# Three rounded products for seven projection groups, and a spread of the last queries on TensorE

## The edit

Seven groups (q3 to q7, k0, k1) get their weights split, in the first batch, into a rounded part (ScalarE) and a rest (GpSimd). From the second batch's projections on, ScalarE rounds the normalised rows, VectorE forms their rest, and a group is three rounded products: twelve matmuls of 256 columns in place of four in fp32. The first batch's own projections stay in fp32. In the last batch the second tile's cross queries are not sent through DRAM: TensorE multiplies them by a shifted selection matrix ("spread"), and VectorE copies the result into q4. To make room, the output of the first window tile is written over the used queries, the held comparisons move to pT, and the context is loaded twice, once in each half of the partitions.

```diff
+SPLIT = (3, 4, 5, 6, 7, 8, 9)
+SPLIT_ORDER = [g for g in SPLIT if g >= QG] + [g for g in SPLIT if g < QG]
+EARLY_SPLIT = 2
...
+        spread = sb("spread", [P, HPT // 2, P + 2], F32R)
...
+        wq_lo = sb("wq_lo", [P, KT, len(SPLIT), 2, P], F32R)
+        wq_hi = sb("wq_hi", [P, KT, len(SPLIT), 2, P], F32R)
...
-        first_out = sb("first_out", [P, PAIRS, R, P])
-        second_out = qs[:, :, 0:NQB // TT].rearrange("p c u r s -> p c (u r s)").rearrange("p c (r n) -> p c r n", r=R)
-        window_o = [first_out[:], second_out]
+        window_o = [qs[:, :, t * NQB // TT:(t + 1) * NQB // TT].rearrange("p c u r s -> p c (u r s)")
+                    .rearrange("p c (r n) -> p c r n", r=R) for t in range(TT)]
...
+        xs_hi, xs_lo = k2p
...
# SyncE
-                for t in range(TT):
+                for t in range(TT if b + 1 < B else 1):
                     cross_queries(b, t)
...
# TensorE, rope_group
                 for half in halves:
+                    if b is not None and g in SPLIT:
+                        j = SPLIT.index(g)
+                        pe.wait_ge(s_xlo, b + 1)
+                        if b == 0:
+                            pe.wait_ge(s_wsplit, SPLIT_ORDER.index(g) + 1)
+                        for k in range(KT):
+                            pe.matmul(o[:, half, :], wq_hi[:, k, j, half, :], xs_hi[:, k, :], start=(k == 0), stop=False)
+                            pe.matmul(o[:, half, :], wq_lo[:, k, j, half, :], xs_hi[:, k, :],
+                                      start=False, stop=False)
+                        for k in range(KT):
+                            mm = pe.matmul(o[:, half, :], wq_hi[:, k, j, half, :], xs_lo[:, k, :],
+                                           start=False, stop=(k == KT - 1))
+                        continue
                     for k in range(KT):
-                        mm = pe.matmul(o[:, half, :], wqk_sb[:, k, g, half, :], xnT[:, 0, k, :],
+                        mm = pe.matmul(o[:, half, :], weights(g)[:, k, 0, half, :], xnT[:, 0, k, :],
                                        start=(k == 0), stop=(k == KT - 1))
...
# TensorE, unit_scores
-                    if j == XU0:
+                    if b == B - 1 and XU0 <= j < XU0 + 2:
+                        wait_drained(pe, f"spread{j - XU0}", b)
+                    elif j == XU0:
                         pe.wait_ge(s_q4[1], 64 * (b + 1))
...
+            def spread_queries(b, half):
+                if half == 0:
+                    pe.wait_ge(s_spread, 2)
+                    wait_drained(pe, "xq1", b)
+                claim(f"spread{half}", b)
+                o = half_banks(f"spread{half}", b)
+                for k in range(2):
+                    for part in range(2):
+                        mm = pe.matmul(o[:, k, :].rearrange("p (g n) -> p g n", g=HG),
+                                       spread[:, 2 * half + k, 1 - part:1 - part + P], q2p[b][part][:, 1],
+                                       start=(part == 0), stop=(part == 1))
+                mm.then_inc(filled(f"spread{half}", b), 1)
...
                         if i == HELD_AT:
+                            spread_queries(b, 0)
+                            spread_queries(b, 1)
                             down(HELD, 1, (0, 1))
...
# VectorE
+            def rows_rest(b):
+                dve.wait_ge(s_xhi, b + 1)
+                dve.tensor_tensor(xs_lo[:], xnT[:, 0], xs_hi[:].bitcast(F32), ALU.subtract).then_inc(s_xlo, 1)
...
                 normalise(rows[b], 1, n, 0, prior)
-                if not more:
+                if more:
+                    rows_rest(b)
+                else:
...
+                    if not more and i == 1:
+                        for half in range(2):
+                            wait_filled(dve, f"spread{half}", b)
+                            dve.tensor_copy(q4[:, 1, 2 * half:2 * half + 2].rearrange("p i g n -> p (i g n)"),
+                                            bank(f"spread{half}", b)).then_inc(drained(f"spread{half}", b), 1)
...
# GpSimd
+            def rest_of_weights(n):
+                pool.wait_ge(s_whalf, n + 1)
+                k = SPLIT.index(SPLIT_ORDER[n])
+                pool.tensor_tensor(wq_lo[:, :, k], wq_raw[:, :, k], wq_hi[:, :, k].bitcast(F32),
+                                   ALU.subtract).then_inc(s_wsplit, 1)
...
+                n = 3 * b + (3 if more else 2)
                 if b == 0:
-                    for c in range(NQB - LATE, WCHUNKS):
+                    pool.wait_ge(s_xn, TT * 2)
+                    for k in range(EARLY_SPLIT):
+                        rest_of_weights(k)
+                    split_weights(NQB - LATE)
+                inverse_root(1, n, (0,))
+                if b == 0:
+                    pool.wait_ge(s_xn, TT * 2 + 1)
+                    for c in range(NQB - LATE + 1, WCHUNKS):
                         split_weights(c)
-                n = 3 * b + (3 if more else 2)
-                inverse_root(1, n, (0,))
+                    for k in range(EARLY_SPLIT, len(SPLIT) - 1):
+                        rest_of_weights(k)
                 inverse_root(1, n, (1,))
+                if b == 0:
+                    pool.wait_ge(s_xn, TT * 2 + 2)
+                    rest_of_weights(len(SPLIT) - 1)
...
# ScalarE
+            def round_rows(b):
+                act.wait_ge(s_kx, 32 * (b + 1))
+                wait_drained(act, "ln1", b)
+                act.activation(xs_hi[:], xnT[:, 0], ACT.Copy).then_inc(s_xhi, 1)
+
+            def half_weights(n):
+                k = SPLIT.index(SPLIT_ORDER[n])
+                act.activation(wq_hi[:, :, k], wq_raw[:, :, k], ACT.Copy).then_inc(s_whalf, 1)
...
-                    elif b and more and i < NQB + 2:
+                    if b == 0 and HEAD <= i < HEAD + EARLY_SPLIT:
+                        half_weights(i - HEAD)
+                    elif b and more and NQB <= i < NQB + 2:
...
                     v_copy("v0", b, 0)
+                    round_rows(b)
+                    if b == 0:
+                        half_weights(EARLY_SPLIT)
...
                     cross_queries(b, t)
+                    if b == 0 and t == 0:
+                        for k in range(EARLY_SPLIT + 1, len(SPLIT)):
+                            half_weights(k)
```

More of the change, by code:

```diff
@@ L96 @@
 HELD = B - 2
-LAST_USES = [("up10", 1), ("wo0", 0), ("wo1", 0), ("ln20", 2), ("xq0", 1), ("late", 1), ("ln21", 0), ("xq1", 0), ("out0", 2),
-             ("out1", 2), ("ln3", 0), ("down", 1)]
+LAST_USES = [("up10", 1), ("wo0", 0), ("wo1", 0), ("ln20", 2), ("xq0", 1), ("late", 1), ("ln21", 0), ("xq1", 0), ("spread0", 0),
+             ("spread1", 2), ("out0", 2), ("out1", 2), ("ln3", 0), ("down", 1)]
 ORDER = [o for o in ORDER if o[1] != B - 1 and o[:2] != ("down", HELD)]
@@ L131, in sem @@
             return es.enter_context(nc.semaphore(name))
-        wqk_sb = sb("wqk_sb", [P, KT, RG, 2, P])
+        with nc.sbuf_tensor("wqk_sb", [P, KT, RG - len(SPLIT), 2, P], F32) as wqk_sb:
+            pass
+        spread = sb("spread", [P, HPT // 2, P + 2], F32R)
+        sb("wqk_others", [P, wqk_sb.shape[1] * wqk_sb.shape[2] * 2 * P - HPT // 2 * (P + 2)])
         wv_sb = sb("wv_sb", [P, KT, KV * HD])
+        with nc.sbuf_tensor("wq_raw", [P, KT, len(SPLIT), 2, P], F32) as wq_raw:
+            pass
+        wq_lo = sb("wq_lo", [P, KT, len(SPLIT), 2, P], F32R)
+        wq_hi = sb("wq_hi", [P, KT, len(SPLIT), 2, P], F32R)
         wo_sb = sb("wo_sb", [P, PAIRS, R, D])
         xwq_sb = sb("xwq_sb", [P, KT, D])
-        xwk_sb = sb("xwk_sb", [L, D])
-        xwv_sb = sb("xwv_sb", [L, D])
+        xwkv_sb = sb("xwkv_sb", [2 * L, D])
+        xwv_sb, xwk_sb = xwkv_sb[0:L, :], xwkv_sb[L:2 * L, :]
         xwo_sb = sb("xwo_sb", [P, HG, D])
@@ L188, in build @@
         swaps = dict(zip(SWAPPED, (prob[:, 1], prob[:, 2], prob[:, 3], pT[:, 0], pT[:, 1])))
-        ctx_sb = sb("ctx_sb", [L, S])
+        ctx_sb = sb("ctx_sb", [2 * L, S])
         k2p = [sb("k2_hi", [P, HG, S], F32R), sb("k2_lo", [P, HG, S], F32R)]
@@ L215, in build @@
         part_late = work[:, 0:2, :].bitcast(BF16).rearrange("p a (b s) -> p (a b) s", b=2)
-        held_bf = first_out[:].rearrange("p c r n -> p (c r n)").bitcast(BF16).rearrange("p (k s) -> p k s", s=S)
+        held_bf = pT[:].rearrange("p c n -> p (c n)").bitcast(BF16).rearrange("p (k s) -> p k s", s=S)
         held_beats, held_part, held_wins = held_bf[:, 0:6, :], held_bf[:, 6:10, :], held_bf[:, 10:14, :]
@@ L232, in build @@
         s_wv = sem("s_wv")
+        s_whalf = sem("s_whalf")
+        s_wsplit = sem("s_wsplit")
+        s_xhi = sem("s_xhi")
+        s_xlo = sem("s_xlo")
         s_wrest = [sem(f"s_w{n}") for n in ("wo", "xattn", "d")]
@@ L280, in build @@
         s_minus = sem("s_minus")
+        s_spread = sem("s_spread")
         s_ranks = sem("s_ranks")
@@ L316, in wait_pT, with weights @@
                 eng.wait_ge(s_pT, u + 1 - (XU0 if k >= XU0 else 0))
+        def weights(g, n=1):
+            if g in SPLIT:
```

(58 more changed lines are left out.)

## What the kernel has to compute

```python
x = x + attn(layernorm(x))       # 32 query heads, 8 key heads of 64, window of 32 keys back
x = x + xattn(layernorm(x), ctx) # 16 heads of 16; k, v = ctx @ Wkv.T; causal
x = x + ffn(layernorm(x))        # (2 of 4 kept of silu(h @ Wg) * (h @ Wu)) @ Wd

# in attn:
q = (x @ wq.T).reshape(B, S, 32, 64)
k = (x @ wk.T).reshape(B, S, 8, 64)
q = q * cos + rotate_half(q) * sin
k = k * cos + rotate_half(k) * sin
```

## Where the time went without the edit

| What | Value |
|---|---|
| median of 3 runs | 413.85 us (413.63 to 414.4) |
| the profiled execution's own time | 414.07 us |
| its span | 412.3 us, 8020 instructions |
| TensorE matmuls busy | 391.8 us (95%) |
| VectorE busy | 287.1 us (70%) |
| ScalarE busy | 209.0 us (51%) |
| GpSimd busy | 160.0 us (39%) |
| chain that ended last, by engine | PE 63%, DVE 18%, issue 6%, ACT 5%, POOL 4%, DMA 2% |
| projection matmuls (line 472) | 77.4 us busy, 320 records, 11% of the chain |
| one 128x512 fp32 product on GpSimd (line 1173) | 1043 ns |
| one 128x512 copy on ScalarE (line 1289) | 600 ns |

### One profiled run, no edit

How to read it: one execution, slowest core, us unless ns; L and a number is a source line. 1 busy time by engine, 2 the same in 40 slices (tenths; PEclk the granted TensorE clock), 3 DMA queues, 4 the chain that set the end, 5 groups by cost and what they waited for, 6 DMA issues and landing times.

```text
span 412.3 us, 8020 instructions
## 1 busy us (share of the span) xinstructions
PE 391.8 (95%) x2967; PEld 316.0 (77%) x2968; DVE 287.1 (70%) x611; ACT 209.0 (51%) x534; POOL 160.0 (39%) x160
## 2 busy tenths in 40 slices
PE   8997999899999999999999999999999999978996
PEld 7676778667699777777789877877788879746895
DVE  4977931788769972788849974588958965565373
ACT  1574731487334841387453752287634835368230
POOL 5562790478411420367610440167732500156000
PEclk9999999999999999999999999999999999989999
DMA  7995420313001300243000400232001300210000
GB/s 221 350 325 147 139 84 27 110 34 82 3 6 52 103 0 27 79 109 91 2 6 2 155 0 2 99 106 72 1 2 54 100 2 17 88 53 0 27 2 25
DMA packets 33446, 28.90 MB, mean 70 GB/s; under 512 B 18688, under 2 KB 28032, under 8 KB 33152
## 3 DMA queue, kind: packets, MB, share of 16 engines
q1 hardware_dynamic: 33408, 28.40, 22.3%
HBM read 19.21 MB, written 5.24 MB: 59 GB/s over the span
## 4 chain that ended last, share of the span: by engine, by line
PE 63%; DVE 18%; issue 6%; ACT 5%; POOL 4%; DMA 2%; SPq 1%; POOLq 0%; DVEq 0%; ACTq 0%
PE ps L604 13%; PE ps L472 11%; PE ps L544 8%; PE ps L671 7%; PE ps L687 3%; PE ps L590 3%; DVE mx L926 3%; PE ps L565 3%; PE ps L481 3%; POOL prob L1173 3%; ACT prob L1279 2%; DVE total L940 2%; DVE rope L896 2%; PE ps L524 2%; PE ps L643 2%
## 5 line engine op out<-in xcount | busy, mean ns | idle before, releaser
L1173 POOL TENSOR_TENSOR prob<-prob,inv 128x512 f32<-128x512 f32 x80 | 83.0, 1043 | 84.1 <-DVE inv L946 84.0
L472 PE MATMUL ps<-xnT,wqk_sb 128*128 128x256 f32 x320 | 77.4, 384 | 0.7 <-DVE rope L896 0.4
L472 PEld LDWEIGHTS ps<-xnT,wqk_sb 128*128 128x128 f32 x320 | 57.8, 190 | 11.2 <-issue 4.6
L1279 ACT ACTIVATE prob<-ps,mx 128x128 f32<-128x128 f32 (+1 forms) x128 | 52.7, 428 | 19.2 <-DVE mx L924 18.1
L1166 POOL TENSOR_TENSOR qs<-rope 128x512 f32<-128x512 f32 x32 | 40.8, 1274 | 43.0 <-DVE rope L896 39.0
L544 PE MATMUL ps<-ident_sb,prob 128*128 128x128 f32 x320 | 49.8, 280 | 4.7 <-POOL prob L1173 4.7
L1289 ACT ACTIVATE pT<-ps 128x512 f32<-128x512 f32 x76 | 45.3, 600 | 12.3 <-PE ps L544 12.0
L896 DVE TENSOR_TENSOR rope<-ps,trig_sb 64x512 f32<-64x512 f32 x70 | 48.2, 688 | 0.9
L544 PEld LDWEIGHTS ps<-ident_sb,prob 128*128 128x128 f32 x320 | 37.6, 142 | 12.8 <-POOL prob L1173 8.1
L1149 POOL TENSOR_TENSOR rstd<-vareps,power 128x1 f32<-128x1 f32 x24 | 13.2, 555 | 77.8 <-DVE vareps L875 77.5
L924 DVE TENSOR_REDUCE mx<-ps 128x2 f32<-128x512 f32 (+1 forms) x48 | 32.7, 690 | 12.5 <-PE ps L524 11.7
(11 more groups left out here) (147 smaller groups left out, 694.8 us busy)
## 6 DMA issues: line engine op xcount, KB each, us to landing
k<-kx SPq DMA_DIRECT2D x32, 128.0 KB, 2.9
q<-qx SPq DMA_DIRECT2D x32, 128.0 KB, 2.6
vb<-v_sb SPq DMA_DIRECT2D x42, 64.0 KB, 2.1
wqk_sb<-in_wqk SPq DMA_DIRECT2D x4, 512.0 KB, 6.7
work<-in_wgu SPq DMA_DIRECT2D x4, 512.0 KB, 8.7
wo_sb<-in_wo SPq DMA_DIRECT2D x1, 2048.0 KB, 14.3
vb<-v_sb SPq DMA_DIRECT2D x36, 32.0 KB, 3.2
wd_sb<-in_wd SPq DMA_DIRECT2D x1, 1024.0 KB, 5.7
```

Source lines behind the costliest of these rows:

```text
L472: mm = pe.matmul(o[:, half, :], wqk_sb[:, k, g, half, :], xnT[:, 0, k, :], start=(k == 0), stop=(k == KT - 1))
L1173: pool.tensor_tensor(p, p, inv[:, i % ND, 0:g].unsqueeze(2).broadcast_to([P, g, 512 // g]), ALU.mult).then_inc(s_norm, 1)
L1279: ins = act.activation(prob[:, i % ND, h * k:(h + 1) * k], ps[:, BANK_S + i % 2, h * k:(h + 1) * k], ACT.Exp, bias=mx[:, i % ND, h:h + 1], ...
```

## Measured

Run time went down by 1.4%.

The changed kernel takes 408.55 us (median of 4 runs, 408.41 to 408.79), the kernel before 414.12 us beside it (4 runs, 413.63 to 415.5): a ratio of 0.9856, with a 95% interval of 0.9834 to 0.9877. The forecast was 409.0 us.

The account below looks back on a forecast made before the run. TensorE was taken to bound the kernel where the projections run. Cheaper projections 4.5 us, less 0.5 us for weight subtractions, plus 0.8 us for the last batch's queries, gave 4.8 us less: 409.0 us, range 406.0 to 412.0 us.

Parts of the forecast that it names:

- all three terms of the sum: Projections 4.5 us less over three batches, first-batch weight subtractions 0.5 us more, last-batch query spread 0.8 us less.
- a group of three rounded products is cheaper than one of fp32: Projection groups on TensorE: twelve rounded matmuls take about 1.46 us against 1.73 to 1.92 us, 0.27 to 0.46 us less.
- five and a half groups a batch: Projection groups counted as on the chain in three batches, at 0.27 us each: 1.5 us a batch, 4.5 us in all.
- TensorE busy for all 20 us, VectorE 2 to 3 us spare: Stretches 180:200 and 280:300, where projections run: TensorE bounds the kernel, so a projection group's cost to it counts.
- GpSimd's seven weight subtractions: First batch, ahead of the second tile's rstd: near 1 us each, nearly fitting, charged 0.5 us.
- the rounding of the rows on ScalarE: Stretch 60:80: ScalarE rounds rows and VectorE subtracts them, about 0.7 us each a batch, both engines mostly idle.
- the spread was worth only 0.8 us: Last batch, second tile's queries: ready some 4 us earlier, but ScalarE's exponentials last until about 364 us; 0.8 us gain.

## Review

### Why the prediction came near, and where it was wrong

The measured 408.55 us lies 0.45 us from the forecast 409.0 us, but that is in part luck: all three terms of the sum were off, one on the one side and two on the other. The main cause of the 5.6 us is two gains of similar size: the cheaper products gave 3.1 us, and the queries spread on TensorE 2.7 us in the last batch. With the queries sent through DRAM again and all else kept, the kernel took 410.86 us, 2.31 us more; with all projections in fp32, their preparation gone and the spread kept, 411.9 us, 3.35 us more.

- That a group of three rounded products is cheaper than one of fp32 held. A group took 1.83 us before and 1.50 us after, 0.33 us less, where 0.27 to 0.46 us was forecast. An fp32 matmul of 256 columns costs 1.73 us / 4 = 0.43 us, a rounded one 0.12 us. The Trainium skill, "FP8 and Floating Point Precision", section "TensorE Precision Notes", says that true FP32 takes four passes through the array; the ratio of 3.6 here comes near that.
- That five and a half groups a batch would come through in full, 4.5 us in all, failed: 3.1 us came (0.87, 1.12 and 1.13 us for the three batches), the worth of some 3.2 groups a batch at the measured 0.33 us. In the kernel after, about 10 us of the chain in each batch's cross units run over VectorE's rope products, ScalarE's exponentials and GpSimd's sum and normalisation, where the chain of the kernel before stayed on TensorE. With the third product left out as well, by estimate some 6 us of exposed TensorE time, the kernel gained only 1.6 us by its stages. The forecast had read "TensorE busy for all 20 us, VectorE 2 to 3 us spare" as room for the whole saving. The spare time does not show the limit: 1.5 us a batch is less than VectorE's 2.3 to 2.8 us in such a stretch and still did not all arrive, as a unit passes through the engines one after another and waits for each in turn.
- That GpSimd's seven weight subtractions would cost 0.5 us failed on the good side: 0, although one took 1.28 us where near 1 us was forecast. The six ahead of the second tile's rstd end at 72.71 us, and the variance that it needs is ready at 72.73 us, so it starts no later than the rest of its batch. That the rounding of the rows on ScalarE (0.62 us a batch) and their rest on VectorE (0.69 us) cost nothing is read from the trace alone, where neither stands on the chain; no run had the preparation without the products.
- That the spread was worth only 0.8 us, since ScalarE had the exponentials of the first tile's four units to do until about 364 us, failed in two ways. The scores of the second tile wait for a free score bank, which the third unit's exponentials give, not the fourth's: in the kernel after the third's end at 360.2 us, the fourth's at 361.6 us, and the scores start at 360.35 us. Counted from the second tile's queries they came 1.38 us earlier, with 0.56 us of waiting for ScalarE left. And the clock was not in the sum at all. While TensorE stood idle for 2.61 us the granted clock fell, to a mean of 0.66 from 365 to 370 us, which is a mix of 2.4 and 1.2 GHz; a unit's four transposes took 1.05 us in place of 0.60 us. Without the idle time the clock stayed at 1.00, worth another 1.31 us. Six matmuls that nothing uses, put there to keep TensorE busy during the same transfer, brought that back too: 20.43 us from the scores to the feed-forward rows in place of 21.96 us. The Trainium skill, "TensorE: Matmul & The Clock Gate", section "What's actually happening", says that the clock is halved by default and activity releases it; the traces of the last batch agree, 0.66 behind the idle time and 1.00 with the filler.
- The start of the profiled execution of the kernel after lay 0.44 us later than that of the kernel before, ahead of everything that the change does there. The other two kernels with the spread started 0.32 and 0.39 us later, the two with the queries through DRAM 0.13 and 0.02 us earlier. With one profile of each, whether this is the change's cost or chance stays open.

Terms as forecast: 4.5 - 0.5 + 0.8 = 4.8 us. As measured in the traces: 3.13 - 0 + 2.69 - 0.42 = 5.40 us, the fall of the span.

### What to carry to other kernels

Where TensorE waits for a transfer, look at the granted clock of the window behind the wait, not only at the length of the wait: here the slow units after it were worth as much as the wait. When work on a nearly full engine gets cheaper, do not take the idle share of the next engine as room for the whole gain: follow one unit through its engines, as each of them, here VectorE and GpSimd, can come onto the chain while it is idle for 2.5 to 5.6 us of 20. A forecast whose total is near can still have every term of its sum wrong, so compare it stage by stage, with an instruction that each stage has.

### What the runs showed of the hardware

The fall of the clock does not come in every execution. In 17 executions of the kernel before beside these experiments the mean granted clock was 1.000 in 3 (412.30 to 412.39 us), 0.996 in 11 (413.90 to 414.33 us) and 0.992 in 3 (415.13 to 415.50 us). So one kernel has three times, 1 to 2 us apart, and its median says which is most frequent. That the 3 kept their clock in the last batch too is inferred from the mean, since none of them was profiled.

A mean of 0.996 does not say where the clock fell. In the profile of the kernel before it was the last batch. The kernel in which unused matmuls filled the wait had 0.996 too, with the clock at 1.00 in the last batch: its slow stretch lay at 30 to 40 us (0.67 and 0.98 in the two halves). The kernel with the queries through DRAM, at 0.992, had both, 0.74 and 0.92 at 30 to 40 us. Just ahead of that early stretch TensorE had been idle for only 0.56 and 0.42 us, and the kernel before kept 1.00 behind the same two gaps. So the length of the gap alone does not decide whether the clock falls, and what does stays open.

The gain depends on it. Against the kernel before's executions at 1.000, some 412.3 us, the changed kernel's 408.55 us are 3.8 us less and not 5.6. Its own four executions had 0.999 or 1.000 and lay within 0.4 us. The kernel with fp32 projections, which spreads the queries as well, had 0.996 in 4 of 10 executions (412.52 to 412.77 us, the others 411.24 to 412.01 us), so that none of the four had a fall may be luck.
